# The opening of a fused four-layer graph kernel: bias point first, three constant semaphores, squares' sums moved to ScalarE, shorter logarithms, four plain fp32 tiles

## The chip, the cores and the metric

The kernel runs on one core of a Trainium2 chip. The metric is the device time of one execution in microseconds (us). One execution was also profiled; its span is counted from its first to its last instruction.

## The reference

Four graph layers follow each other on x (4096 x 128) with one dense 4096 x 4096 matrix adj. The change lies in what comes ahead of the first product with adj, in the first layer (hyperbolic):

```
h   = relu(layernorm(x))
mx  = h @ W.T
res = tanh(|mx| / |h| * artanh(|h|)) * mx / |mx|        # then clipped to the ball
b   = tanh(|bias|) * bias / |bias|                      # the bias point, clipped to the ball
m   = mobius_add(res, b)      # a*mx + c*b, with a and c for each row from |res|^2, res.b and |b|^2
xt  = artanh(|m|) * m / |m|
s   = adj @ xt                                          # the first sweep
...
```

Each layer then multiplies by adj once or twice (fp32 in, fp32 accumulation). The output is x after the fourth layer, 4096 x 128.

## The kernel before

The core holds x as 32 tiles of 128 rows. A product with adj is done in two half-sweeps of 32 tiles each; there are 14 half-sweeps (`SWEEPS`). A tile is 128 x 2048 of adj (1 MB), loaded from HBM into one of four slots (`raw`); five tiles are kept on the chip (`kept`, tiles 4, 9 and 14 of the first half, 4 and 9 of the second).

Most tiles are split: ScalarE rounds the tile to `hi` (`hi_part`, L601, in the sweeps whose row or column sums are wanted with the sum as a by-product), VectorE forms `lo = raw - hi` (`lo_part`, L836), both engines split four operand tiles at a time (`split_group`, L740 and L1113), and TensorE adds up three products in fp32r, four matmuls each: x_hi*lo, x_hi*hi and x_lo*hi (L1314). There are two slots for `lo`, four for `hi`. Tiles listed in `WHOLE` for a half-sweep are multiplied as they are, in plain fp32 (four matmuls, which the profile counts as eight), and need no split; a sweep with sums still rounds them for the sums, and the product waits for that.

The load queue (SyncE) reuses the slot of a split tile when its `lo` is there, and that of a plain tile when its product is done (`tile_done`). Each engine's program is written out by hand in order; engines meet on counting semaphores, one step counter for each of VectorE, ScalarE and TensorE (`did` counts a step up, `wait` waits for a named one).

The opening (`enter()` on each engine, tiles in two halves of 16): VectorE takes the statistics of x (L796 to L804), ScalarE the root (L622) and normalises with ReLU (L625), TensorE transposes (L1218), VectorE copies back (L863), TensorE multiplies by W (L1223), and both engines build sums of squares and of products with the bias point: `hh`, the squares of h (VectorE, L864 and L785), `mx_sq`, the squares of mx (ScalarE, L543, sixteen instructions each followed by a read of the sum), `mb`, mx times the bias point (VectorE, L869 and L785). The bias point (`bias_point`, L609 to L615 and L842 to L849) was computed between the two halves' `mx_sq`. Then VectorE walks through some 70 steps on 128 x 32 numbers, from `floor` (L872) over `h_clip`, artanh, `arg2`, ScalarE's tanh, `m_guard` (L905), ScalarE's root `m_norm` (L646), `m_floor` (L908), a second artanh to `c_out` (L914). ScalarE scales the bias for each row (`cb`, L652, 32 tiles), and VectorE writes the operand (`out0`, `out1`, L920, 16 tiles each). The names `w(i)`, `v(i)` and `bb` are small buffers.

## Time and profile before

| what | value |
|---|---|
| median of three runs | 1833.33 us (1831.38 to 1835.13) |
| span of the profiled execution, the one time recorded for it | 1834.5 us |
| TensorE busy | 1641.8 us, 89% of the span |
| VectorE busy | 1494.4 us, 81% |
| ScalarE busy | 1214.9 us, 66% |
| from HBM | 457.90 MB, 252 GB/s over the span |

The shares are means over all stages; the change lies in the first 80 us, where another engine is the last one in turn.

### The profile page before, as it was taken

Reading aid. Unit: us, or ns where it says so; the run is one execution under the profiler, and the core shown is the slowest. Engines: PE = TensorE matmul, PEld = TensorE weight load, DVE = VectorE, ACT = ScalarE, POOL = GpSimd, SP = SyncE. Lnnn points to the kernel's source line nnn. Section 1 sums busy time; section 2 is a strip of 40 time slices with the busy share of each in tenths; the row PEclk is TensorE's granted clock in tenths of the full one; section 3 lists DMA queues with packets and bytes.
Section 4 is the critical chain, followed back from the end, with each engine's and each line's share of the span. In section 5 each row is a group of like instructions: output and inputs, shape, how many; then the busy total and the mean of one; then the engine's idle time right before and its main releaser. Section 6 shows DMA issues by size and latency. Waiting matters only on the chain.

```text
span 1834.5 us, 21153 instructions
## 1 busy us (share of the span) xinstructions
PE 1641.8 (89%) x6904; PEld 1259.7 (69%) x6904; DVE 1494.4 (81%) x1302; ACT 1214.9 (66%) x1348; POOL 197.6 (11%) x155
## 2 busy tenths in 40 slices
PE   3399898999999999999999999998889999785786
PEld 2277676777887777787776777775667667463565
DVE  7787888878888888888887888876999999674565
ACT  6678877777777778777667776755545555374564
POOL 0000000000000000000000000000000000288884
PEclk8699999999999999999999999998999999898988
DMA  5298895989797989998888888952001221586684
GB/s 176 93 351 340 318 379 211 372 297 379 277 382 293 379 304 355 333 378 325 332 316 315 327 301 319 347 201 92 1 6 52 78 77 51 180 304 215 216 288 137
DMA packets 76603, 463.08 MB, mean 252 GB/s; under 512 B 9328, under 2 KB 18928, under 8 KB 22000
## 3 DMA queue, kind: packets, MB, share of 16 engines
q1 hardware_dynamic: 72432, 453.73, 66.9%
q0 software_dynamic: 4096, 8.40, 1.4%
q8 instruction: 41, 0.67, 0.2%
q14 instruction: 34, 0.28, 0.0%
HBM read 457.90 MB, written 4.19 MB: 252 GB/s over the span
## 4 chain that ended last, share of the span: by engine, by line
PE 55%; DVE 15%; POOL 8%; DMA 8%; ACT 7%; issue 6%; SPq 1%; ACTq 0%; DVEq 0%; POOLq 0%
PE ps L1314 40%; POOL operand L1180 8%; DVE lo L836 5%; DMA raw<-adj_t 5%; ACT hi L604 3%; PE ps L1273 2%; PE ps L1207 2%; PE ps L1276 2%; PE ps L1274 2%; PE ps L1275 2%; DVE top L1091 2%; PE ps L1257 2%; DMA operand<-rows,near_at 2%; DVE top_at L1094 1%; ACT operand L532 1%
## 5 line engine op out<-in xcount | busy, mean ns | idle before, releaser
L836 DVE TENSOR_TENSOR lo<-raw,hi 128x2048 fp32r<-128x2048 f32 x393 | 898.5, 2291 | 190.1 <-PE ps L1314 112.7
L1314 PE MATMUL ps<-hi,split_x 128*128 128x512 f32 x3280 | 826.1, 395 | 0.0
L1314 PEld LDWEIGHTS ps<-hi,split_x 128*128 128x128 f32 x3280 | 626.0, 191 | 137.4
L604 ACT CAST hi<-raw 128x2048 fp32r<-128x2048 f32 x274 | 520.9, 1911 | 190.3 <-DMA raw<-adj_t 174.6
L1314 PE MATMUL ps<-lo,split_x 128*128 128x512 f32 x1640 | 470.0, 409 | 125.5 <-DVE lo L836 76.2
L1314 PEld LDWEIGHTS ps<-lo,split_x 128*128 128x128 f32 x1640 | 293.7, 191 | 239.4 <-issue 94.0
L601 ACT ACTIVATE hi<-raw 128x2048 fp32r<-128x2048 f32 x123 | 235.7, 1917 | 70.1 <-DMA raw<-adj 35.1
L1180 POOL DMA_INDIRECT operand<-rows,near_at x128 | 185.6, 1450 | 135.2 <-DMA rows<-operand 96.5
L1153 POOL CAST split_x<-hi 128x512 fp32r (+1 forms) x16 | 9.3, 612 | 1345.5 <-DVE hi L1038 1242.2
L1273 PE MATMUL ps<-lo,two_rows 128*128 128x512 f32 x256 | 110.8, 433 | 26.9 <-ACT work L713 18.7
L713 ACT ACTIVATE operand<-ps,neg_sq 128x1024 f32<-128x1024 f32 x64 | 71.2, 1117 | 95.9 <-PE ps L1276 88.7
L1276 PE MATMUL ps<-hi,split_x 128*128 128x512 f32 x256 | 104.6, 409 | 0.0
L1274 PE MATMUL ps<-hi,split_x 128*128 128x512 f32 x256 | 104.3, 407 | 0.0
L1275 PE MATMUL ps<-hi,split_x 128*128 128x512 f32 x256 | 103.9, 406 | 0.0
L713 ACT ACTIVATE work<-ps,neg_sq 128x1024 f32<-128x1024 f32 x64 | 70.2, 1111 | 44.4 <-PE ps L1276 41.3
L666 ACT ACTIVATE operand<-operand,near_w 128x128 f32<-128x128 f32 x128 | 40.9, 391 | 87.2 <-DMA operand<-rows,near_at 87.2
L1091 DVE MAX8 top<-operand 128x8 f32<-128x4096 f32 x16 | 70.8, 4427 | 17.5 <-ACT operand L713 15.8
L1273 PEld LDWEIGHTS ps<-lo,two_rows 128*128 128x128 f32 x256 | 50.4, 197 | 48.4 <-ACT work L713 25.7
L1113 DVE TENSOR_TENSOR split_x<-operand,split_x 128x512 fp32r<-128x512 f32 x108 | 74.1, 686 | 0.9 <-issue 0.5
L1091 DVE MAX8 top<-work 128x8 f32<-128x4096 f32 x16 | 70.6, 4414 | 3.9 <-ACT work L713 3.9
L1094 DVE FIND_INDEX8 top_at<-top,work 128x8 uint32<-128x4096 f32 x16 | 70.7, 4419 | 0.0
L1094 DVE FIND_INDEX8 top_at<-top,operand 128x8 uint32<-128x4096 f32 x16 | 70.7, 4419 | 0.0
(204 smaller groups left out, 1117.2 us busy)
## 6 DMA issues: line engine op xcount, KB each, us to landing
raw<-adj_t SPq DMA_DIRECT2D x357, 1024.0 KB, 5.5
raw<-adj SPq DMA_DIRECT2D x64, 1024.0 KB, 5.3
kept<-adj_t SPq DMA_DIRECT2D x5, 1024.0 KB, 8.4
rows<-operand SPq DMA_DIRECT2D x8, 256.0 KB, 2.5
operand<-rows,near_at POOLq DMA_INDIRECT x128
out<-res SPq DMA_DIRECT2D x8, 256.0 KB, 4.8
weight_ident<-eye SPq DMA_DIRECT2D x1, 64.0 KB, 7.0
weight_ball<-w_ball_t SPq DMA_DIRECT2D x1, 64.0 KB, 3.9
```

The costliest lines, as they stand in the source:

```text
L601: nc.scalar.activation(hi[:, n % HI, :], tile, ACT.Identity, accum_out=sums[:, half, bass.ds(t + BODY * i, 1)]).then_inc(hi_ready, 1)
L604: nc.scalar.copy(hi[:, n % HI, :], tile).then_inc(hi_ready, 1)
L713: nc.scalar.activation(dist[k % 2][:, c * 2 * BANK:(c + 1) * 2 * BANK], ps[:, 4 + c % 2 * 2:6 + c % 2 * 2, :].rearrange("p b n -> p (b n)" ...
L836: nc.vector.tensor_tensor(lo[:, n % LO, :], loaded(s, t), hi[:, n_hi % HI, :].bitcast(F32), ALU.subtract).then_inc(lo_ready, 1)
L1091: nc.vector.max(top[:, g % 2, r, :], dist[k % 2][:, :]).then_inc(ranked, 1)
L1094: nc.vector.max_index(top_at[:, g % 2, r, :], top[:, g % 2, r, :], dist[k % 2][:, :]).then_inc(ranked, 1)
L1180: nc.gpsimd.indirect_dma_start(near_rows[:, k % GROUP, t, :], None, rows_dram, bass.IndirectOffsetOnAxis(ap=near_at[:, k, t:t + 1], axis=0 ...
L1273: nc.tensor.matmul(bank, two_rows[:], sq_row[:, cols], start=True, stop=False)
L1274: nc.tensor.matmul(bank, z_lo, zT[:, 0, cols], start=False, stop=False)
L1275: nc.tensor.matmul(bank, z_hi, zT[:, 1, cols], start=False, stop=False)
L1276: ins = nc.tensor.matmul(bank, z_hi, zT[:, 0, cols], start=False, stop=True)
L1314: ins = nc.tensor.matmul(ps[:, 4 * half + b, :], w, tile[:, b * BANK:(b + 1) * BANK], start=(t == 0 and j == 0), stop=True, skip_group_che ...
```

## The change

Five things are altered, all ahead of the first half-sweep or in its first tiles.

- The bias vector is the first transfer, and the constants arrive on three semaphores: the bias, the two matrices that the opening needs, and the rest. `bias_point()` stands at the beginning of `enter()` on both engines.
- The squares of h in the second half are summed by ScalarE (`hh1`), between its two `mx_sq` passes.
- artanh takes the logarithms of 1+u and 1-u on ScalarE and subtracts them, where VectorE formed (1+u)/(1-u) and ScalarE took one logarithm.
- The first four tiles of the first half-sweep are plain fp32 (`WHOLE[0]`); the two splits that VectorE made ahead of the half-sweep are gone.
- ScalarE rounds tile 2 ahead of `cb` and tile 3 between the halves of `cb`; `cb` counts a step for each quarter, and `out` follows by quarters.

```diff
--- before.py
+++ after.py
@@ -40,7 +40,7 @@
 PEELED = 16
 LOOPS = (NK - PEELED) // BODY
 EARLY = 12
-AHEAD_HI, AHEAD_LO = 4, 2
+AHEAD_HI = 4
 RAW, HI, LO = 4, 4, 2
 KEPT = ((4, 9, 14), (4, 9))
 QUARTER = HK // 4
@@ -68,7 +68,7 @@
 
 
 
-WHOLE = [(), (1, 8, 9, 10), (7, 10), (4,), (), (4, 7), (4,),
+WHOLE = [(0, 1, 2, 3), (1, 8, 9, 10), (7, 10), (4,), (), (4, 7), (4,),
          (), (4,), (4, 7, 9), (5, 9), (2, 4), range(PEELED), (3, 4, 7, 9)]
 for _s in range(NS):
     assert _s == LAST or all(t < PEELED - RAW - 1 for t in WHOLE[_s])
@@ -81,21 +81,23 @@
-ARTANH_V = ["plus", "minus", "inv", "ratio", "sq", "p1", "p2", "p3", "p4", "small", "gap", "pick", "artanh"]
+ARTANH_V = ["sq", "p1", "p2", "p3", "p4", "small", "logs", "gap", "pick", "artanh"]
...
@@ -317,8 +319,8 @@
         raw_in = [sem(f"raw_in{i}") for i in range(RAW)]
         kept_in = {at: sem(f"kept_in{at[0]}_{at[1]}") for at in kept_tiles}
         x_in = [sem("x_in0"), sem("x_in1")]
-        const_in = sem("const_in")
-        CONSTS = 11
+        ball_in, mix_in, const_in = sem("ball_in"), sem("mix_in"), sem("const_in")
+        CONSTS = 8
         hi_ready = sem("hi_ready")
         lo_ready = sem("lo_ready")
         tile_done = sem("tile_done")
@@ -416,14 +418,18 @@
 
         @block.sync
         def _(sp):
+            def every_row(src):
+                return src.rearrange("(a f) -> a f", a=1).broadcast_to([P, P])
+
+            sp.dma_start(ball_bias[:], every_row(b_ball)).then_inc(ball_in, 16)
             for h in range(2):
                 sp.dma_start(half_of(res, h), half_of(x.rearrange("(k p) f -> p k f", p=P), h)).then_inc(x_in[h], 16)
-            for name, src in (("ident", eye), ("ball", w_ball_t), ("swish", w_swish), ("in", w_in),
-                              ("out", w_out), ("embed", w_embed), ("last", w_last)):
+            for name, src in (("ident", eye), ("ball", w_ball_t)):
+                sp.dma_start(weights[name][:], src).then_inc(mix_in, 16)
+            for name, src in (("swish", w_swish), ("in", w_in), ("out", w_out), ("embed", w_embed), ("last", w_last)):
                 sp.dma_start(weights[name][:], src).then_inc(const_in, 16)
-            for name, src in (("ball", b_ball), ("swish", b_swish), ("embed", b_embed), ("last", b_last)):
-                sp.dma_start(bias[name][:], src.rearrange("(a f) -> a f", a=1).broadcast_to([P, P])
-                             ).then_inc(const_in, 16)
+            for name, src in (("swish", b_swish), ("embed", b_embed), ("last", b_last)):
+                sp.dma_start(bias[name][:], every_row(src)).then_inc(const_in, 16)
 
             rows_view = rows_dram.rearrange("(k p) f -> p k f", p=P)
 
@@ -605,7 +611,7 @@
 
             def bias_point():
 
-                act.wait_ge(const_in, 16 * CONSTS)
+                act.wait_ge(ball_in, 16)
                 nc.scalar.activation(sink(2)[:, 0:P], ball_bias[:], ACT.Square, accum_out=bb[:, 0:1]).then_inc(setup_a, 1)
                 act.wait_ge(setup_a, 1)
                 nc.scalar.activation(bb[:, 1:2], bb[:, 0:1], ACT.Sqrt).then_inc(setup_a, 1)
@@ -615,8 +621,14 @@
                 nc.scalar.activation(sink(3)[:, 0:P], ball_bias[:], ACT.Square, accum_out=bb[:, 6:7]).then_inc(setup_a, 1)
                 act.wait_ge(setup_a, 4)
 
+            def logs(u, pre):
+
+                nc.scalar.activation(w(18), u, ACT.Ln, bias=1.0)
+                did(0, pre + "ln", nc.scalar.activation(w(19), u, ACT.Ln, bias=1.0, scale=-1.0))
+
             def enter():
 
+                bias_point()
                 for h in range(2):
                     wait(act, "v", 0, f"vareps{h}")
                     did(0, f"std{h}", nc.scalar.activation(half_of(w(6), h), half_of(w(5), h), ACT.Sqrt))
@@ -629,14 +641,15 @@
                 steps.own()
                 for h in range(2):
                     if h == 1:
-                        bias_point()
+                        for _ in square_sums(0, "hh1", by_tile(sink(2)), half_of(rows, 1), half_of(w(9), 1)):
+                            pass
                     for _ in square_sums(0, f"mx_sq{h}", by_tile(sink(h)), nat(h), half_of(w(10), h), repeat(0),
                                          lambda q: wait(act, "p", 0, f"mx_{q}{h}")):
                         pass
-                wait(act, "v", 0, "hh_sum1")
+                wait(act, "v", 0, "hh_sum0")
                 did(0, "norms", nc.scalar.activation(sm[:, 11:13, :], sm[:, 9:11, :], ACT.Sqrt))
-                wait(act, "v", 0, "h_ratio")
-                did(0, "h_ln", nc.scalar.activation(w(19), w(18), ACT.Ln))
+                wait(act, "v", 0, "h_clip")
+                logs(w(14), "h_")
                 wait(act, "v", 0, "arg2")
                 did(0, "tanh", nc.scalar.activation(w(27), w(26), ACT.Tanh))
 
@@ -644,16 +657,18 @@
                 hi_part(0, 1)
                 wait(act, "v", 0, "m_guard")
                 did(0, "m_norm", nc.scalar.activation(w(11), w(9), ACT.Sqrt))
-                wait(act, "v", 0, "m_ratio")
-                did(0, "m_ln", nc.scalar.activation(w(19), w(18), ACT.Ln))
+                wait(act, "v", 0, "m_clip")
+                logs(w(14), "m_")
+                hi_part(0, 2)
                 wait(act, "v", 0, "c_out")
                 for h in range(2):
                     for k in range(h * HK, (h + 1) * HK):
                         ins = nc.scalar.activation(by_tile(flat2(work))[:, k, :], ball_bias[:], ACT.Copy,
                                                    scale=sm[:, 32, k:k + 1])
-                    did(0, f"cb{h}", ins)
-                hi_part(0, 2)
-                hi_part(0, 3)
+                        if k % QUARTER == QUARTER - 1:
+                            did(0, f"cb_{k % HK // QUARTER}{h}", ins)
+                    if h == 0:
+                        hi_part(0, 3)
 
             enter()
 
@@ -813,10 +828,6 @@
 
             def artanh(e, pre, u, dst):
 
-                did(e, pre + "plus", nc.vector.tensor_scalar(w(15), u, 1.0, None, ALU.add))
-                did(e, pre + "minus", nc.vector.tensor_scalar(w(16), u, -1.0, 1.0, ALU.mult, ALU.add))
-                did(e, pre + "inv", nc.vector.reciprocal(w(17), w(16)))
-                did(e, pre + "ratio", nc.vector.tensor_tensor(w(18), w(15), w(17), ALU.mult))
                 did(e, pre + "sq", nc.vector.tensor_tensor(w(20), u, u, ALU.mult))
                 did(e, pre + "p1", nc.vector.tensor_scalar(w(21), w(20), 1.0 / 7, 1.0 / 5, ALU.mult, ALU.add))
                 did(e, pre + "p2", nc.vector.tensor_tensor(w(21), w(21), w(20), ALU.mult))
@@ -824,6 +835,7 @@
                 did(e, pre + "p4", nc.vector.scalar_tensor_tensor(w(21), w(21), 1.0, u, ALU.add, ALU.mult))
                 did(e, pre + "small", nc.vector.tensor_scalar(w(22), u, 0.1, None, ALU.is_lt))
                 wait(dve, "a", e, pre + "ln")
+                did(e, pre + "logs", nc.vector.tensor_tensor(w(19), w(18), w(19), ALU.subtract))
                 did(e, pre + "gap", nc.vector.scalar_tensor_tensor(w(23), w(19), -0.5, w(21), ALU.mult, ALU.add))
                 did(e, pre + "pick", nc.vector.tensor_tensor(w(23), w(23), w(22), ALU.mult))
                 did(e, pre + "artanh", nc.vector.scalar_tensor_tensor(dst, w(19), 0.5, w(23), ALU.mult, ALU.add))
@@ -852,6 +864,7 @@
 
             def enter():
 
+                bias_point()
                 for h in range(2):
                     dve.wait_ge(x_in[h], 16)
                     for _ in norm_stats(0, range(h * HK, (h + 1) * HK), lambda i: half_of(w(i), h), iter(()), str(h)):
@@ -861,9 +874,9 @@
                     for q, cols in enumerate(BANKS):
                         wait(dve, "p", 0, f"hT_{q}{h}")
                         did(0, f"hT_{q}{h}", nc.vector.tensor_copy(work[:, h, cols], acc(h)[:, cols]))
-                    did(0, f"hh{h}", nc.vector.tensor_tensor(by_tile(pad[h]), half_of(rows, h), half_of(rows, h), ALU.mult))
-                    did(0, f"hh_sum{h}", row_sum(half_of(w(9), h), by_tile(pad[h])))
-                bias_point()
+                    if h == 0:
+                        did(0, "hh0", nc.vector.tensor_tensor(by_tile(pad[0]), half_of(rows, 0), half_of(rows, 0), ALU.mult))
+                        did(0, "hh_sum0", row_sum(half_of(w(9), 0), by_tile(pad[0])))
                 for h in range(2):
                     wait(dve, "a", 0, f"mx_sq{h}")
                     did(0, f"mb{h}", nc.vector.tensor_tensor(by_tile(pad[h]), nat(h), per_feature(ball_bias), ALU.mult))
@@ -903,7 +916,6 @@
                 did(0, "cc", nc.vector.tensor_tensor(w(36), w(32), w(32), ALU.mult))
                 did(0, "m_sum", nc.vector.scalar_tensor_tensor(w(9), w(36), bb[:, 6:7], w(35), ALU.mult, ALU.add))
                 did(0, "m_guard", nc.vector.tensor_scalar(w(9), w(9), 0.0, None, ALU.max))
-                lo_part(0, 0)
                 wait(dve, "a", 0, "m_norm")
                 did(0, "m_floor", nc.vector.tensor_scalar(w(11), w(11), MIN_NORM, None, ALU.max))
                 did(0, "m_clip", nc.vector.tensor_scalar(w(14), w(11), MAX_NORM, None, ALU.min))
@@ -912,10 +924,10 @@
                 did(0, "m_scale", nc.vector.tensor_tensor(w(25), w(25), w(24), ALU.mult))
                 did(0, "a_out", nc.vector.tensor_tensor(w(31), w(31), w(25), ALU.mult))
                 did(0, "c_out", nc.vector.tensor_tensor(w(32), w(32), w(25), ALU.mult))
-                lo_part(0, 1)
                 for h in range(2):
-                    wait(dve, "a", 0, f"cb{h}")
                     for k in range(HK):
+                        if k % QUARTER == 0:
+                            wait(dve, "a", 0, f"cb_{k // QUARTER}{h}")
                         n_ = h * HK + k
                         ins = nc.vector.scalar_tensor_tensor(operand[0][:, n_, :], nat(h)[:, k, :], sm[:, 31, n_:n_ + 1],
                                                              by_tile(flat2(work))[:, n_, :], ALU.mult, ALU.add)
@@ -1117,7 +1129,7 @@
                 for t in range(PEELED):
                     if (s, t // GROUP) in sx_no and t % GROUP == 0:
                         split_group(t // GROUP)
-                    if (s, t) in lo_no and lo_no[s, t] >= AHEAD_LO:
+                    if (s, t) in lo_no:
                         lo_part(s, t)
                     if (s, t) in NEAR_AT:
                         sum_near(NEAR_AT[s, t])
@@ -1210,7 +1222,7 @@
                         steps.did(e, f"nat{k // QUARTER}", ins)
 
 
-            pe.wait_ge(const_in, 16 * CONSTS)
+            pe.wait_ge(mix_in, 32)
             for h in range(2):
                 for q in range(4):
                     wait(pe, "a", 0, f"h_{q}{h}")
@@ -1223,6 +1235,7 @@
                         ins = nc.tensor.matmul(nat(h)[:, k, :], by_tile(work[:, h, :])[:, k, :], weights["ball"][:],
                                                start=True, stop=True)
                     steps.did(0, f"mx_{q}{h}", ins)
+            pe.wait_ge(const_in, 16 * CONSTS)
 
             for s, (mat, half, src, kind) in enumerate(SWEEPS):
                 if s == LAST:
```

The first place is the beginning of ScalarE's program, where the rows of before start with the root of the first statistics. In these rows sm, bb, hi, operand and res are buffers, and a bracket names the semaphores waited for.

```order
L622 ACT_TABLE_LOAD
L622 ACTIVATE sm<-sm 128x16 [waits v_step]
L625 ACTIVATE operand<-res,sm 128x128 [waits v_step]
L625 ACTIVATE operand<-res,sm 128x128 x15
L622 ACTIVATE sm<-sm 128x16 [waits v_step]
```

These are the rows of the change at the same place (its lines have other numbers; L634 is the root, L637 the ReLU).

```order
L615 ACT_TABLE_LOAD
L615 ACTIVATE hi,bb<-ball_bias 128x128 [waits ball_in]
L617 ACT_TABLE_LOAD
L617 ACTIVATE bb<-bb 128x1 [waits setup_a]
L619 ACT_TABLE_LOAD
L619 ACTIVATE bb<-bb 128x1 [waits setup_v]
L621 ACTIVATE hi,bb<-ball_bias 128x128 [waits setup_v]
L634 ACT_TABLE_LOAD [waits v_step]
L634 ACTIVATE sm<-sm 128x16 [waits setup_a]
L637 ACTIVATE operand<-res,sm 128x128 [waits v_step]
```

The bias point's four instructions with three table loads now stand ahead of the root, and the root's own load waits for VectorE's step.

The second place is VectorE around `m_guard` before: the split `lo` stands between `m_guard` (L905) and `m_floor` (L908).

```order
L904 SCALAR_TENSOR_TENSOR sm<-sm,bb 128x32 [waits v_step]
L905 TENSOR_SCALAR sm<-sm 128x32 [waits v_step]
L836 TENSOR_TENSOR lo<-raw,hi 128x2048 [waits hi_ready,v_step]
L908 TENSOR_SCALAR sm<-sm 128x32 [waits a_step]
L909 TENSOR_SCALAR sm<-sm 128x32 [waits v_step]
L816 TENSOR_SCALAR sm<-sm 128x32 [waits v_step]
```

In the change `m_guard` is L918, `m_floor` L920 and `sq` of the second artanh L831.

```order
L917 SCALAR_TENSOR_TENSOR sm<-sm,bb 128x32 [waits v_step]
L918 TENSOR_SCALAR sm<-sm 128x32 [waits v_step]
L920 TENSOR_SCALAR sm<-sm 128x32 [waits a_step,v_step]
L921 TENSOR_SCALAR sm<-sm 128x32 [waits v_step]
L831 TENSOR_TENSOR sm<-sm 128x32 [waits v_step]
```

The split is gone, and the step that waits for ScalarE's root follows `m_guard` directly.

The third place is TensorE at the beginning of the first half-sweep, before.

```order
L1223 MATMUL ps<-weight_ball,work 128x128 x3
L1314 MATMUL ps<-lo,split_x 128x512 [waits hi_ready,lo_ready,sx_lo,v_step]
L1314 MATMUL ps<-lo,split_x 128x512 x3
L1314 MATMUL ps<-hi,split_x 128x512 x8
L1314 MATMUL ps<-lo,split_x 128x512 [waits lo_ready,hi_ready,sx_lo]
```

The same place in the change, where L1327 is the line of the products.

```order
L1235 MATMUL ps<-weight_ball,work 128x128 x3
L1327 MATMUL ps<-raw,operand 128x512 [waits raw_in0,v_step,hi_ready,const_in]
L1327 MATMUL ps<-raw,operand 128x512 x3
L1327 MATMUL ps<-raw,operand 128x512 [waits hi_ready,raw_in1,v_step]
L1327 MATMUL ps<-raw,operand 128x512 x3
```

The first product no longer waits for splits of the tile or of the operand (`lo_ready`, `sx_lo`), but for the raw tile, its rounding and VectorE's step.

## Rows read from the trace of the kernel before

**Rows 1.** The waits of 0 to 150 us: who waited, total us, times, longest.
```profile
PE ps L1314 <- DVE split_x L1113: 45.5, 1, 45.5
```

**Rows 2.** The chain that ended last: start us, length us, what.
```profile
0.82 0.86 SPq L420
...
11.53 5.19 DMA bias_last<-b_last
...
62.69 9.46 ACT work L652 x32
72.25 4.23 DVE operand L920 x16
...
77.33 10.15 PE ps L1314 x36
```

**Rows 3.** DMA issues of 0 to 150 us: count, KB each, median us to landing.
```profile
raw<-adj_t SPq DMA_DIRECT2D x27, 1024.0 KB, 5.4
kept<-adj_t SPq DMA_DIRECT2D x3, 1024.0 KB, 8.4
...
ball_bias<-b_ball SPq DMA_DIRECT2D x1, 64.0 KB, 2.8
```

**Rows 4.** The timeline of ScalarE: start us, us, operation, [idle before it].
```profile
12.78 6.26 ACT L625 ACTIVATE operand<-res,sm 128x128 f32<-128x128 f32 x16 [0.60 <-DVE sm L808]
...
26.03 0.28 ACT L543 ACTIVATE hi<-ps 128x128 fp32r<-128x128 f32 x1
...
30.30 0.31 ACT L609 ACTIVATE hi<-ball_bias 128x128 fp32r<-128x128 f32 x1
...
35.02 0.20 ACT L613 ACTIVATE bb<-bb 128x1 f32<-128x1 f32 x1 [2.78 <-DVE bb L842]
...
40.52 1.28 ACT L637 ACT_TABLE_LOAD   x1
41.81 0.26 ACT L637 ACTIVATE sm<-sm 128x64 f32<-128x64 f32 x1
...
50.10 1.89 ACT L601 ACTIVATE hi<-raw 128x2048 fp32r<-128x2048 f32 x1
```

**Rows 5.** The timeline of VectorE.
```profile
7.44 3.19 DVE L796 BATCH_NORM_STATS2 stats<-res 128x6 f32<-128x128 f32 x16 [7.44 <-DMA res<-x]
...
36.33 2.29 DVE L869 TENSOR_TENSOR operand<-ps,ball_bias 128x2048 f32<-128x2048 f32 x1 [0.52 <-ACT hi L615]
...
45.62 0.20 DVE L872 TENSOR_SCALAR sm<-sm 128x64 f32<-128x64 f32 x1
...
46.06 0.18 DVE L816 TENSOR_SCALAR sm<-sm 128x32 f32<-128x32 f32 x1
...
47.11 0.19 DVE L820 TENSOR_TENSOR sm<-sm 128x32 f32<-128x32 f32 x1
...
50.30 0.18 DVE L881 TENSOR_SCALAR sm<-sm 128x32 f32<-128x32 f32 x1 [0.37 <-ACT sm L641]
...
55.93 2.29 DVE L836 TENSOR_TENSOR lo<-raw,hi 128x2048 fp32r<-128x2048 f32 x1
58.14 0.17 DVE L908 TENSOR_SCALAR sm<-sm 128x32 f32<-128x32 f32 x1
```

**Rows 6.** The timeline of TensorE (a plain tile counts eight records).
```profile
90.44 1.13 PE L1314 MATMUL ps<-lo,split_x 128*128 128x512 f32 x4
...
196.75 3.59 PE L1314 MATMUL ps<-raw,operand 128*128 128x512 f32 x8
200.18 3.60 PE L1314 MATMUL ps<-kept,operand 128*128 128x512 f32 x8
```

**Rows 7.** Two stretches: length, busy PE, PEld, DVE, ACT, POOL, granted clock, DMA share, GB/s.
```profile
80.00:81.00 1.00, 1.00 (x4) 0.79 (x3) 0.00 (x0) 0.00 (x0) 0.00 (x0) 0.58 0.00 0
...
125.00:150.00 25.00, 24.65 (x107) 19.20 (x106) 21.10 (x12) 18.22 (x21) 0.00 (x0) 1.00 0.99 366
```

More of the change, by code:

```diff
@@ L90 @@
         "v": [n + "0" for n in NORM_V] + [n + "1" for n in NORM_V]
-        + [f"{n}{h}" for h in range(2) for n in ("hT_0", "hT_1", "hT_2", "hT_3", "hh", "hh_sum")] + ["mb0", "mb_sum0", "mb1", "mb_sum1", "floor", "h_clip"]
+        + ["hT_00", "hT_10", "hT_20", "hT_30", "hh0", "hh_sum0", "hT_01", "hT_11", "hT_21", "hT_31"]
+        + ["mb0", "mb_sum0", "mb1", "mb_sum1", "floor", "h_clip"]
         + ["h_" + n for n in ARTANH_V]
@@ L97 @@
         "a": ["std0", "h_00", "h_10", "h_20", "h_30", "std1", "h_01", "h_11", "h_21", "h_31",
-              "mx_sq0", "mx_sq1", "norms", "h_ln", "tanh", "m_norm", "m_ln", "cb0", "cb1"],
+              "mx_sq0", "hh1", "mx_sq1", "norms", "h_ln", "tanh", "m_norm", "m_ln"]
+        + [f"cb_{q}{h}" for h in range(2) for q in range(4)],
         "p": [f"{n}_{q}{h}" for h in range(2) for n in ("hT", "mx") for q in range(4)]},
```

## The prediction

> **What bounds the kernel now.** I read the waits of the opening first, then the chain that ends last, then the opening engine by engine. Of the span's 1834.5 us the changed code covers only the beginning, up to the first product. The waits say that TensorE stood idle for one stretch of 45.5 us there, and what ended it was the split of the operand [rows 1]. In the chain that stretch is one serial walk: DMA issue, setup, small VectorE steps, then 9.46 us of ScalarE scaling the bias (`cb`), 4.23 us of VectorE writing the second half's operand, and at 77.33 the first product [rows 2]. Behind 77.33 TensorE runs nearly without a gap, so whatever moves the first product moves the rest of the kernel, unless the tiles cannot follow. The question is therefore when tile 4, the first one that is treated alike in both kernels, starts: before, at 90.44 [rows 6].
>
> **The start, part by part.** I follow the chain and give the new time of each milestone.
>
> *Bias first.* VectorE now handles the bias point ahead of the statistics, so these wait for both x and the bias point. The first issue stands at 0.82 [rows 2]; a bias transfer lands in 2.8 us [rows 3], so about 3.6. Then ScalarE's chain: square and sum (0.43 as from 30.30), a table load (1.28), the root (0.2), a table load for tanh (1.28), and from tanh to the release 35.02 to 36.33 = 1.31 [rows 4, 5]: 3.6 + 4.55 = 8.2. The old order paid one of these loads; in the new one square, root and tanh each find another table, as the order shows. x had come at 7.44 [rows 5] and is now queued behind the bias, about 0.5 later: 8.0. I take 8.3 for the first statistics. Bounds: 7.9 (the bias is no obstacle), and 10.6 if the bias takes the 5.2 us that the last constant took [rows 2].
>
> *A table load on the chain.* The order shows that the root table's load before `std0` carries the wait for `vareps0`, where before the load stood at the program's start and waited for nothing. So 1.28 [rows 4] is exposed. From the statistics' start to the first ReLU before: 12.78 - 7.44 = 5.34; now 5.34 + 1.28 = 6.62, so the first ReLU stands at 14.9 to 15.0. I use 15.0, a loss of 2.2.
>
> *Earlier constants.* TensorE's transposes need the first four ReLUs (15.0 + 1.6 = 16.6), so releasing them from the last constant, which landed at 11.53 + 5.19 = 16.7 [rows 2], is worth nothing: VectorE copies them only after the second half's shift, a ReLU block later. If that cover were gone it would be worth some 5 us, the time between the two early constants and 16.7.
>
> *Second squares' sums on ScalarE.* ScalarE from the first ReLU to the first square took 26.03 - 12.78 = 13.25, and one pass of sixteen squares 30.30 - 26.03 = 4.27 [rows 4]. Now three passes follow each other: 15.0 + 13.25 + 3 x 4.27 = 41.1. VectorE is rid of 4.65 us (two of the four instructions from 36.33 to 45.62 [rows 5] were of this size and kind) and of the bias point, but its second `mb` waits for the last pass of squares. It starts at 41.2 and with its sum takes 4.65: `floor` starts at 45.8, against 45.62 before. The work taken off VectorE has become a wait for ScalarE; the load of the root table at 40.52 disappears behind it. Reading SBUF in place of PSUM may cost between 0.25 and 0.31 a square, 4.0 to 4.9 for a pass; I keep 4.27.
>
> *Shorter logarithms.* Four instructions go, 47.11 - 46.06 = 1.05, and one of 0.22 comes (two such steps took 46.06 - 45.62 = 0.44) [rows 5]: -0.83, twice. The second logarithm on ScalarE lies beside VectorE's six polynomial steps (1.3 us), the table load of the first beside the `mb` pass. The second time the load follows `m_norm` directly and load plus two logarithms (1.28 + 0.45) end where the polynomial does; I count nothing for it, at most 0.3. From `floor` to `m_guard`'s end before: 55.93 - 45.62 = 10.31; now 9.48, so 55.3.
>
> *Splits taken out.* `lo` of tile 0 (2.29 at 55.93 [rows 5]) covered the trip to ScalarE for `m_norm`. Without it the trip shows, as at 50.30, where 0.37 were idle: `m_floor` at 55.3 + 0.37 = 55.65, against 58.14. From there to `cb` before: 62.69 - 58.14 = 4.55 [rows 2, 5], now 3.72: 59.4. ScalarE's rounding of tile 2 (1.89 [rows 4] plus the read of its sum) fits between the logarithms' end at 57.3 and 59.3. The split of tile 1 lay under `cb` and frees nothing.
>
> *Quarters and the first product.* `cb` takes 9.46 / 32 = 0.296 a tile [rows 2]; sixteen end at 64.1, and VectorE follows by quarters, so that only one quarter, 4.23 / 4 = 1.06, is left: `out0` at 65.3. Plain tiles need no split, so TensorE starts at 65.4 in place of 77.33: 11.9 earlier. Rounding tile 3 ends by 66.1, long before that tile's turn.
>
> *Four plain tiles.* A plain tile takes 200.18 - 196.75 = 3.43 [rows 6]. The granted clock was half until about 80.8 [rows 7], 3.5 us after the first product; I take the same, so 1.75 are lost again. 4 x 3.43 + 1.75 = 15.5, where before the four took 90.44 - 77.33 = 13.1. Tile 4 starts at 65.4 + 15.5 = 80.9: **9.5 us earlier** than 90.44. Its rounding and split, after the second `cb` (70.8) and `out1` (71.9), end by 76.
>
> **What must follow.** A plain tile gives its slot back when its product is done, not when its split is. The loads of tiles 5 to 8 thus leave at 70.5, 74.0, 77.4 and 80.9; with 5.4 us to land [rows 3] tile 8 is there at 86.3. TensorE wants it at 80.9 + 4 x 2.75 = 91.9; rounding and split (1.99 + 2.29) need it by 87.6. So 1.3 us are to spare, and tiles 9 to 14 keep about 1. I count nothing. The extra register steps on TensorE's queue in later loops are issued ahead; nothing.
>
> **The sum**, in us gained: -0.2 up to `floor` (2.2 lost at the start, 2.0 won back), 0.83 for the first logarithm, 1.9 for the split taken out ahead of `m_floor`, 0.83 for the second logarithm, 8.6 from `cb` to the first product (77.33 - 62.69 = 14.64 becomes 6.0), -2.4 for plain tiles: 9.5 in all. Against the profiled span 1834.5 that is 1825.0; the median of the runs shown is 1833.33, 1.2 lower, and gives **1823.8**.
>
> **Rivals.**
> *Transfers set the pace.* For it: near the end of the half-sweep the DMA engines were 0.99 busy at 366 GB/s [rows 7], 2.87 us a tile against TensorE's 2.77, and a kept tile took 8.4 to land [rows 3]. With 8.4 tile 8 lands at 89.3, 1.7 late, and the backlog is never made up. Against: TensorE was busy for 24.65 us of those same 25 [rows 7], so the transfers kept up. 1.7 lost, up to 2.5: 1826.
> *Table switches cost more than their row.* Three are exposed in the opening and one before the second logarithms. At two loads' length each, 2.57, that is 3 x 1.28 + 1.2 = 5.0 lost: 1828.8. Against it: the load at 40.52 ends at 41.80 and the root starts at 41.81 [rows 4]. The Trainium skill (ScalarE: Activation LUTs, What ACT_TABLE_LOAD costs) puts a drain of about 1380 ns on top of the load for every switch, which speaks against this change; by that rule the time would be 1829. The row at 41.81 shows no such drain.
> *The second half still holds the first product.* If TensorE's wait counted up to `out1` (71.9), tile 4 would start at 87.4, 3.0 ahead: 1830.3. The order shows a wait for a VectorE step there, and the code names `out0`.
> *Slower: the low clock stays.* If plain products leave the granted clock at half, each us there costs half a us. The gain of 9.5 is gone when the rise comes at 88 in place of 69, and by 98 the time is 1838. For it: the clock had risen on split products [rows 7]; against: plain ones ran at full level at 196.75 [rows 6].
>
> **How the numbers follow.** About 0.2% (3.7 us) is what a measurement of this kernel tells from no change. Forecast 0.74 (1822 to 1825.5, from the bounds of the first statistics and the square pass), transfers 0.13, table switches 0.05, second half 0.04, clock 0.02, anything else 0.02. All but the third, the fourth and half of the rest are faster by more than 3.7: 0.93; within 0.04; slower 0.03. The range goes from 1820.5 (a bias that is no obstacle, cheaper squares, and the 2 us by which runs shown lie apart from their median) to 1828, which takes in the transfers' case.
>
> **What would show it.** In the new profile: first statistics at 8.3, a table load between `vareps0` and `std0`, first ReLU at 15.0, `floor` at 45.8 with VectorE idle some 4 us before its second `mb`, `cb` at 59.4, TensorE's first product at 65.4, its clock up near 69, tile 4 near 80.9, and no DMA wait of TensorE before tile 16. The forecast fails if the bias lands late, if a square pass over SBUF is dearer than 4.9, or if tiles 5 to 9 land after their turn.

## The result, and the profile of the changed kernel

The changed kernel took 1821.72 us in the median of four runs (1819.06 to 1827.27), the kernel before 1832.45 us beside it (1831.38 to 1835.13). The ratio is 0.9933, 95% interval [0.991, 0.9956]: of 1833 us, 12.3 us gained, between 8 and 16.5. This ratio is not the quotient of the two medians, which lie 10.7 us apart; the gains below go by the ratio. The forecast was 1823.8, a gain of 9.5, with a range from 1820.5 to 1828. The median 1821.72 lies in it; 0.9933 of 1832.45 is 1820.2, 0.3 us below its low end. So the direction and the order of the milestones were as forecast, and the gain was larger.

The profiled execution of the changed kernel was the longest of the four (1827.27 us, span 1825.5), so its span is no measure of the gain; its milestones are. The one long wait of TensorE in the opening is still there, for another step, as the waits of 0 to 150 us show (who waited, total us, times, longest):

```profile
PE ps L1327 <- DVE operand L932: 32.1, 1, 32.1
...
ACT hi L607 <- DMA raw<-adj_t: 20.8, 22, 3.1
...
DVE operand L882 <- ACT hi L549: 4.7, 2, 4.5
ACT L634 <- DVE sm L819: 4.6, 1, 4.6
```

TensorE waited 45.5 us for a split of the operand [rows 1]; now it waits 32.1 us for `out0`, the operand itself. The wait began at 66.27 - 32.10 = 34.17, where that of before (45.47 unrounded) began at 77.33 - 45.47 = 31.86: the products with W, ahead of it, end 2.3 later, which is the loss at the start. ScalarE's timeline shows the new order at the start (start us, length us, operation, [idle before it <- what ended it]):

```profile
3.86 0.31 ACT L615 ACTIVATE hi<-ball_bias 128x128 fp32r<-128x128 f32 x1 [1.82 <-DMA ball_bias<-b_ball]
...
4.28 1.28 ACT L617 ACT_TABLE_LOAD   x1
5.57 0.20 ACT L617 ACTIVATE bb<-bb 128x1 f32<-128x1 f32 x1
5.79 1.28 ACT L619 ACT_TABLE_LOAD   x1
...
12.97 1.28 ACT L634 ACT_TABLE_LOAD   x1 [4.65 <-DVE sm L819]
14.26 0.21 ACT L634 ACTIVATE sm<-sm 128x16 f32<-128x16 f32 x1
15.08 1.26 ACT L637 ACTIVATE operand<-res,sm 128x128 f32<-128x128 f32 x3 [0.60 <-DVE sm L823]
...
32.60 0.31 ACT L549 ACTIVATE hi<-operand 128x128 fp32r<-128x128 f32 x1
...
37.42 0.28 ACT L549 ACTIVATE hi<-ps 128x128 fp32r<-128x128 f32 x1
...
56.12 1.28 ACT L626 ACT_TABLE_LOAD   x1
...
59.94 0.40 ACT L666 ACTIVATE work<-ball_bias,sm 128x128 f32<-128x128 f32 x1 [0.29 <-DVE sm L926]
```

The reader sees the load at 12.97 behind a wait: ScalarE was idle for 4.65 us until VectorE's step came, and only then loaded the table, so 1.28 us lie bare, as forecast. The first ReLU stands at 15.08 (before 12.78, [rows 4]). The moved squares run from 32.60 to 37.42. On VectorE:

```profile
8.41 0.68 DVE L811 BATCH_NORM_STATS2 stats<-res 128x6 f32<-128x128 f32 x3 [0.52 <-ACT hi L621]
...
41.75 2.29 DVE L882 TENSOR_TENSOR operand<-ps,ball_bias 128x2048 f32<-128x2048 f32 x1 [4.47 <-ACT hi L549]
44.08 2.29 DVE L800 TENSOR_REDUCE sm<-operand 128x16 f32<-128x2048 f32 x1
46.40 0.20 DVE L885 TENSOR_SCALAR sm<-sm 128x64 f32<-128x64 f32 x1
...
56.21 0.18 DVE L920 TENSOR_SCALAR sm<-sm 128x32 f32<-128x32 f32 x1 [0.37 <-ACT sm L659]
```

VectorE is idle for 4.47 us ahead of its second `mb` and reaches `floor` at 46.40, later than before (45.62, [rows 5]): up to here the change has lost 0.8. `m_floor` at 56.21 stood at 58.14. TensorE, and its granted clock around the first products (stretch, length, busy PE, PEld, DVE, ACT, POOL, clock, DMA share, GB/s):

```profile
66.27 16.34 PE L1327 MATMUL ps<-raw,operand 128*128 128x512 f32 x32 [32.10 <-DVE operand L932]
82.04 1.49 PE L1327 MATMUL ps<-lo,split_x 128*128 128x512 f32 x4
...
146.45 1.20 PE L1327 MATMUL ps<-lo,split_x 128*128 128x512 f32 x4 [0.32 <-DVE lo L848]
```

```profile
68.00:71.00 3.00, 3.00 (x5) 1.33 (x4) 2.96 (x12) 3.00 (x12) 0.00 (x0) 0.50 0.00 0
71.00:72.00 1.00, 1.00 (x3) 0.39 (x3) 0.96 (x5) 0.80 (x2) 0.00 (x0) 0.98 0.00 0
```

Tile 4 starts at 82.04, 8.4 us ahead of 90.44 [rows 6]. I call this difference the lead. TensorE has no wait at all from there to 146.45, and that one is 0.32 us.

### The profile page after: what moved, and what is told of

Same layout as the page of the kernel before. It is cut to its first block, busy times and chain, and to the rows that moved or that the text cites. A ratio compares the mean times of both kernels' runs of the same rounds, so it can differ in the third digit from the quotient of the medians.

```text
span 1825.5 us, 21145 instructions
## 1 busy us (share of the span) xinstructions
PE 1643.1 (90%) x6888; PEld 1255.8 (69%) x6888; DVE 1480.4 (81%) x1289; ACT 1220.9 (67%) x1382; POOL 198.6 (11%) x155
## 4 chain that ended last, share of the span: by engine, by line
PE 54%; DVE 15%; POOL 8%; DMA 8%; ACT 8%; issue 6%; ACTq 0%; DVEq 0%; SPq 0%; POOLq 0%
PE ps L1327 40%; POOL operand L1192 8%; DVE lo L848 6%; DMA raw<-adj_t 5%; DVE top L1103 2%; PE ps L1286 2%; ACT hi L610 2%; PE ps L1219 2%; PE ps L1289 2%; PE ps L1287 2%; PE ps L1288 2%; PE ps L1270 2%; DVE top_at L1106 2%; DMA raw<-adj 2%; DMA operand<-rows,near_at 1%
## 5 line engine op out<-in xcount | busy, mean ns | idle before, releaser
L848 DVE TENSOR_TENSOR lo<-raw,hi 128x2048 fp32r<-128x2048 f32 x389 | 889.6, 2291 | 191.8 <-PE ps L1327 103.7
L1327 PE MATMUL ps<-hi,split_x 128*128 128x512 f32 x3248 | 819.6, 395 | 0.0
L1327 PEld LDWEIGHTS ps<-hi,split_x 128*128 128x128 f32 x3248 | 620.6, 191 | 136.3
L1327 PE MATMUL ps<-lo,split_x 128*128 128x512 f32 x1624 | 464.4, 408 | 78.0 <-DVE lo L848 74.7
L1327 PEld LDWEIGHTS ps<-lo,split_x 128*128 128x128 f32 x1624 | 292.2, 190 | 190.5 <-issue 81.5
L1327 PE MATMUL ps<-raw,operand 128*128 128x512 f32 x160 | 76.0, 626 | 41.6 <-DVE operand L932 32.1
L1327 PEld LDWEIGHTS ps<-raw,operand 128*128 128x128 f32 x160 | 32.0, 202 | 78.3 <-issue 77.5
```

What stands on the lines that cost most here:

```text
L848: nc.vector.tensor_tensor(lo[:, n % LO, :], loaded(s, t), hi[:, n_hi % HI, :].bitcast(F32), ALU.subtract).then_inc(lo_ready, 1)
L1327: ins = nc.tensor.matmul(ps[:, 4 * half + b, :], w, tile[:, b * BANK:(b + 1) * BANK], start=(t == 0 and j == 0), stop=True, skip_group_che ...
```

## The experiments

Theory A in the expectations is the prediction's: a change in the opening is worth what it does to the start of TensorE's work, and the parts are worth what their rows say. What stood against it each time stands in the expectation, and what became of it behind the runs. All kernels are versions of the changed one but for the two that are said to start from the kernel before. Gain is (1 - ratio) x 1833 us.

| run | lead of tile 4, us | ratio [95%] | gain, us |
|---|---|---|---|
| changed, first comparison | 8.4 | 0.9933 [0.9910, 0.9956] | 12.3 |
| e1_again | 9.4 | 0.9929 [0.9906, 0.9952] | 13.0 |
| e11_again_2 | 7.9 | 0.9934 [0.9911, 0.9956] | 12.1 |
| e17_again_3 | 9.4 | 0.9938 [0.9914, 0.9962] | 11.4 |
| e2_swap | 13.4 | 0.9897 [0.9878, 0.9915] | 18.9 |
| e8_swap_preload | 14.2 | 0.9928 [0.9898, 0.9958] | 13.2 |
| e10_swap_preload_2 | 14.0 | 0.9915 [0.9898, 0.9933] | 15.6 |
| e18_preload | 10.3 | 0.9933 [0.9909, 0.9956] | 12.3 |
| e9_squares_on_vector | 8.6 | 0.9943 [0.9923, 0.9964] | 10.4 |
| e7_bias_late | 7.4 | 0.9956 [0.9934, 0.9977] | 8.1 |
| e3_split_tiles | 2.3 | 0.9995 [0.9980, 1.0011] | 0.9 |
| e4_plain_only | 4.4 | 0.9984 [0.9966, 1.0003] | 2.9 |
| e13_delay_1 | 7.6 | 0.9971 [0.9949, 0.9992] | 5.3 |
| e14_delay_2 | 5.7 | 0.9969 [0.9947, 0.9991] | 5.7 |
| e15_delay_3 | 2.7 | 0.9992 [0.9973, 1.0011] | 1.5 |
| e16_delay_4 | 0.9 | 0.9998 [0.9974, 1.0022] | 0.4 |
| e6_delayed (five copies) | -0.2 | 0.9998 [0.9977, 1.0019] | 0.4 |
| e5_before_again | 0.1 | 0.9988 [0.9964, 1.0012] | 2.2 |

**The parts, one at a time.** First the changed kernel again, and the two square passes in the other order, so that VectorE's second `mb` no longer stands behind the moved pass:

> The changed kernel, unaltered, for more runs and a second trace. Theory A (the time follows the start of tile 4, which stood 8.4 us earlier in the first trace): tile 4 at 82.0 again, gain 8 to 9.5 us, the rest of the 11 us seen is scatter of later stages between runs. Theory B (something behind the first half-sweep also got faster): gain 11 us or more again, and the lead at the ends of the later half-sweeps grows above 8.4 in both traces at the same place.

> The changed kernel with ScalarE's square pass over mx of the second half ahead of the pass over h (hh1). Theory A with the wait for ScalarE as what the moved squares cost: VectorE's second mb starts at 37.3 instead of 41.75, floor at 42.1 instead of 46.4 (now held by the pass over h), first product at 62.0, tile 4 at 77.7, time 4.3 us below the changed kernel. Rival (the transfers of tiles 5 to 9 hold the half-sweep from there on): first product at 62.0 too, but the ends of the half-sweep move by less than 2 us.

```diff
-              "mx_sq0", "hh1", "mx_sq1", "norms",
+              "mx_sq0", "mx_sq1", "hh1", "norms",
...
-                    if h == 1:
-                        for _ in square_sums(0, "hh1", ...
+                for _ in square_sums(0, "hh1", ...      # behind the loop over h
```

VectorE's timeline with the swap:

```profile
37.37 2.29 DVE L881 TENSOR_TENSOR operand<-ps,ball_bias 128x2048 f32<-128x2048 f32 x1
39.70 2.29 DVE L799 TENSOR_REDUCE sm<-operand 128x16 f32<-128x2048 f32 x1
42.11 0.20 DVE L884 TENSOR_SCALAR sm<-sm 128x64 f32<-128x64 f32 x1
```

The idle time ahead of the second `mb` is gone, `floor` comes 4.29 earlier (42.11 against 46.40), and TensorE starts at 61.82. The wait that the change made (4.47) is thus real and worth nearly its whole length. The rival, transfers that hold the half-sweep, falls: the first plain tile of the second half-sweep, here in the changed kernel and in e2, comes 4.7 earlier too.

```profile
166.76 3.60 PE L1327 MATMUL ps<-raw,operand 128*128 128x512 f32 x8
```

```profile
162.02 3.60 PE L1326 MATMUL ps<-raw,operand 128*128 128x512 f32 x8
```

Next, tiles 0 to 3 split again with everything else kept, and the plain tiles alone on top of the kernel before:

> The changed kernel with the first four tiles split again and VectorE's two splits at their old places. Theory A: the split ahead of m_floor costs 1.9 us again, the first product waits for out1 and the operand's split (75.2), the four tiles take 13.1 us: tile 4 at 88.3, 6.3 us above the changed kernel and about 2 below the kernel before. Rival (plain tiles bring nothing, as their later slots and longer products eat the earlier start): within 1.5 us of the changed kernel.

> The kernel before with the four plain tiles alone (and without the two splits ahead). Theory A: m_floor at 56.3, cb at 60.8, out0 at 69.8 (it waits for all sixteen cb tiles), first product at 69.9, tile 4 at 85.7: 4.8 us below the kernel before. Rival (plain tiles bring nothing without the rest): within 1.5 us of the kernel before.

```diff
-WHOLE = [(0, 1, 2, 3), (1, 8, 9, 10), ...
+WHOLE = [(), (1, 8, 9, 10), ...                 # e3; e4 is the reverse, on the kernel before
...
+                lo_part(0, 0)                   # e3, behind m_guard
+                lo_part(0, 1)                   # e3, behind c_out
```

TensorE in e3, whose first product waits for a split again, and VectorE, where this split stands behind the second half's operand (`out1`, L934):

```profile
69.84 4.56 DVE L934 SCALAR_TENSOR_TENSOR operand<-ps,sm,work 128x128 f32<-128x128 f32 x16 [1.52 <-ACT work L666]
74.43 0.69 DVE L1127 TENSOR_TENSOR split_x<-operand,split_x 128x512 fp32r<-128x512 f32 x1
...
75.33 2.04 PE L1329 MATMUL ps<-lo,split_x 128*128 128x512 f32 x4 [40.98 <-DVE split_x L1127]
...
88.14 1.15 PE L1329 MATMUL ps<-lo,split_x 128*128 128x512 f32 x4
```

Without the plain tiles the lead is 2.3 and no gain can be told; with them alone it is 4.4 (first product at 70.12, tile 4 at 86.01), and the time does not tell that from nothing (2.9, interval from -0.5 to 6.2). By the start of tile 4 the four plain tiles are worth 6.1 (88.14 - 82.04) with the rest and 4.4 without: the second half's operand is waited for only where tiles are split, so what shortens the first half's way pays in full only with plain tiles. Then the bias point back at its old place, and the moved squares back on VectorE:

> The changed kernel with the bias point back between ScalarE's passes of squares, as before (its transfer stays first). Theory A: no table load before the first root, first ReLU at 13.2 instead of 15.08, but 3.3 us of bias point between the passes: VectorE's second mb at 43.2, floor at 47.8 instead of 46.4, tile 4 and the time 1.4 us later than the changed kernel's. Rival (the loss of 2.3 us at the start is what counts): 1 to 2 us faster than the changed kernel.

> The changed kernel with the second half's squares of h back on VectorE (product and sum), the rest unaltered. Theory A: ScalarE's second pass over mx ends at 36.9 and VectorE is the last one instead, copies to 32.5, squares to 37.1, two mb of 4.65: floor at 46.4 as in the changed kernel, tile 4 within 0.3 us of it, so the move was worth nothing. Rival (the move gained the 4.65 us that it takes off VectorE): floor and tile 4 4 to 5 us later than in the changed kernel.

```diff
-                bias_point()                    # e7: ahead of the statistics
+                        bias_point()            # e7: between the passes of squares
...
-                    if h == 1:                  # e9
-                        for _ in square_sums(0, "hh1", ...
+                    did(0, f"hh{h}", nc.vector.tensor_tensor(by_tile(pad[h]), ...
+                    did(0, f"hh_sum{h}", row_sum(half_of(w(9), h), by_tile(pad[h])))
```

`floor` in e7 and in e9, on VectorE:

```profile
43.21 2.29 DVE L882 TENSOR_TENSOR operand<-ps,ball_bias 128x2048 f32<-128x2048 f32 x1 [4.49 <-ACT hi L549]
...
47.86 0.20 DVE L885 TENSOR_SCALAR sm<-sm 128x64 f32<-128x64 f32 x1
```

```profile
41.72 2.29 DVE L878 TENSOR_TENSOR operand<-ps,ball_bias 128x2048 f32<-128x2048 f32 x1
44.04 2.29 DVE L797 TENSOR_REDUCE sm<-operand 128x16 f32<-128x2048 f32 x1
46.36 0.20 DVE L881 TENSOR_SCALAR sm<-sm 128x64 f32<-128x64 f32 x1
```

The bias point first is worth 1.46 at `floor` (47.86 - 46.40), so the rival of e7 falls. The move of the squares is worth nothing, and the rival of e9 falls: VectorE with the work in it reaches `floor` at 46.36, and without it, waiting for ScalarE, at 46.40. The old logarithms, in one profiled run:

> The changed kernel with the old artanh (ratio on VectorE, one logarithm), one look at the trace only. Theory A: each artanh 0.83 longer, cb at 61.6 instead of 59.94, first product at 67.9. Rival (ScalarE's second logarithm and its table load had become the bound): cb at less than 0.5 later.

```diff
-ARTANH_V = ["sq", "p1", ..., "small", "logs", "gap", "pick", "artanh"]
+ARTANH_V = ["plus", "minus", "inv", "ratio", "sq", "p1", ..., "small", "gap", "pick", "artanh"]
```

`cb` came at 61.62, 1.68 later than 59.94 (2 x 0.83 = 1.66 by the rows of before). The run took 1829.76 us.

Two parts were not taken out by themselves. For the quarters of `cb` there is e4, which has the plain tiles without them: from `cb` (60.91) to the first product it took 9.2 us, with the quarters 6.3 (59.94 to 66.27). Of the semaphores, that of the bias is what lets the bias point come first. The one of the two matrices gained nothing that the trace of the changed kernel shows: the last constant was issued at 11.7 and landed 5.2 us later, at 16.9, and the first transpose started at 16.87, when the first four ReLUs were done; VectorE copied only from 22.04 on.

**The bare table load.** One more root on ScalarE of a column that nothing reads, right behind the bias point, with the swap (twice) and without it:

> The swap of the square passes plus one root of a spare number right behind the bias point, so that the root's table is loaded while VectorE takes its statistics. Theory A: no table load between vareps0 and std0, first ReLU at 13.8 instead of 15.08, floor at 40.8, first product at 60.6, tile 4 at 75.8: 1.3 us below the swap alone, 15 below the kernel before. Rival (a table switch costs more than its 1.28, which then shows as a gain above 2 us).

> The swap of the passes and the early root once more, for more runs of the version that starts earliest: tile 4 at 76.2 again, 14 us ahead of the kernel before; time 14 us below it within the scatter of 4 us.

> The changed kernel with one more root on ScalarE of a column that nothing reads, right behind the bias point, so that the table for the variance's root is loaded while the statistics run. Nothing of the reference is left out. Both theories: first ReLU at 13.8, floor at 45.1, first product at 65.0, tile 4 at 80.0 to 81.2, about 1.3 earlier than in the changed kernel, so 9.9 ahead of before. Theory C: gain 9.9, ratio 0.9946. Theory D: 14, ratio 0.9924.

```diff
+                nc.scalar.activation(bb[:, 7:8], bb[:, 6:7], ACT.Sqrt)
```

ScalarE in e18:

```profile
8.42 1.28 ACT L632 ACT_TABLE_LOAD   x1
9.71 0.20 ACT L632 ACTIVATE bb<-bb 128x1 f32<-128x1 f32 x1
13.00 0.22 ACT L635 ACTIVATE sm<-sm 128x16 f32<-128x16 f32 x1 [3.08 <-DVE sm L820]
13.81 6.27 ACT L638 ACTIVATE operand<-res,sm 128x128 f32<-128x128 f32 x16 [0.60 <-DVE sm L824]
```

The load now lies beside the statistics; the first ReLU comes at 13.81 in place of 15.08, 1.27 earlier, which is the load's own 1.28 and no more. `floor` came at 45.17, and with the swap at 40.74 (42.11 without the extra root). With the swap and the early load the first product starts at 60.45 and the lead is 14.2 and 14.0. Both versions with the swap beat the changed kernel's mean lead of 8.8 by 4.6 to 5.4 us, and they beat it in the median where they ran beside it (swap 1819.51 against 1822.36, swap and early load 1821.64 against 1826.44); which of the two is the faster, the ratios (0.9897; 0.9928, 0.9915) leave open.

**Does the time follow the start?** The changed kernel's gain stayed above its lead in every comparison. The same program was therefore started later, by one to five copies of 128x2048 on ScalarE ahead of `cb` (the expectation of one copy means this place by "the second capacitor's store"), and the kernel before was compared with itself:

> The changed kernel with five copies of 128x2048 on ScalarE ahead of cb, 9.7 us of idle work, each waited for; the rest is the changed kernel. Theory A (the time follows the start of tile 4): cb at 69.3, first product at 75.6, tile 4 at 91.2, time of the kernel before within 3 us. Theory B (the changed program gains some 4 us behind the opening whatever its start): 3 to 5 us below the kernel before although tile 4 starts later than there.

> The kernel before, unaltered, as if it were a change: a measure of what the comparison can tell and a second trace of it. Theory A: ratio 1.000 with an interval of about 0.002, first product at 77.3 and tile 4 at 90.4 as in the first trace. Theory B (the ranking stage is slower in this kernel than in the changed one by its program): the 32 rankings span 305 us again with some ten long steps of 10.8 us, against 299 to 302 in the traces of the changed kernel and of the swap. Rival to B: the number of long steps differs from trace to trace of one kernel.

> The changed kernel with one copy of 128x2048 on ScalarE ahead of the second capacitor's store, 1.92 us by the row of five (9.60). Work: nothing of the reference is left out. Both theories: the copy's end, so cb, at 61.5, first product at 68.1, tile 4 at 84.0, so 6.5 ahead of before. Theory C (the time follows the lead one for one, and what three comparisons gave beyond it is chance): gain 6.5 against before, ratio 0.9965. Theory D (a stage later on, the rankings, is shorter by an amount that grows evenly with the lead): 6.5 times 12.5/8.6, 9.4, ratio 0.9949, and the ranking stage at about 303.5. Theory E (that stage jumps between two lengths, at some start): 6.5 + 3.9 = 10.4, ratio 0.9943, ranking stage 302 to 303.

> Two such copies, 3.84 us. Both theories: cb at 63.4, first product at 70.0, tile 4 at 85.9, so 4.6 ahead. Theory C: gain 4.6, ratio 0.9975. Theory D: 6.7, ratio 0.9964, ranking stage at about 304. Theory E: 8.5 (ranking stage 302 to 303, ratio 0.9954) or 4.6 (305.7, 0.9975), by the side of the jump on which it lies.

> Three such copies, 5.76 us. Both theories: cb at 65.4, first product at 71.9, tile 4 at 87.8, so 2.7 ahead. Theory C: gain 2.7, ratio 0.9985. Theory D: 3.9, ratio 0.9979, ranking stage at about 304.7. Theory E: 6.6 (302 to 303, ratio 0.9964) or 2.7 (305.7, 0.9985).

> Four such copies, 7.68 us. Both theories: cb at 67.3, first product at 73.8, tile 4 at 89.7, so 0.8 ahead. Theory C: gain 0.8, ratio 0.9996. Theory D: 1.2, ratio 0.9994, ranking stage at about 305.3. Theory E: 4.7 (302 to 303, ratio 0.9974) or 0.8 (305.7, 0.9996).

```diff
+                for i in range(5):              # 1, 2, 3, 4 in e13 to e16
+                    nc.scalar.copy(sink(3), flat(half_of(res, 0))).then_inc(setup_a, 1)
+                    act.wait_ge(setup_a, 5 + i)
                 wait(act, "v", 0, "c_out")
```

ScalarE in e6; the row of five copies is the dose:

```profile
59.59 9.60 ACT L664 CAST hi<-res 128x2048 fp32r<-128x2048 f32 x5
69.23 2.15 ACT L669 ACTIVATE work<-ball_bias,sm 128x128 f32<-128x128 f32 x7
```

With five copies, 9.60 us of them, `cb` comes 9.29 later, and the program with all its other edits gains nothing (ratio 0.9998). At the four starts between, the gains 5.3, 5.7, 1.5 and 0.4 lie within 2.3 of the leads 7.6, 5.7, 2.7 and 0.9. So the gain hangs on the start, and theory B of e6 falls.

The theories B (of e5), D and E name a stage near the end as the place of what goes beyond the lead: the ranking stage, 32 top-8 searches on VectorE. It would be shorter in the changed program whatever its start (B), or the shorter the greater the lead (D), or shorter from some lead on (E). Its first and last search, from which I count its length, in the changed kernel and in the kernel before:

```profile
1258.61 4.43 DVE L1103 MAX8 top<-operand 128x8 f32<-128x4096 f32 x1 [8.80 <-ACT operand L728]
...
1561.06 4.41 DVE L1103 MAX8 top<-work 128x8 f32<-128x4096 f32 x1
```

```profile
1264.66 4.43 DVE L1091 MAX8 top<-operand 128x8 f32<-128x4096 f32 x1 [9.09 <-ACT operand L713]
...
1570.23 4.41 DVE L1091 MAX8 top<-work 128x8 f32<-128x4096 f32 x1
```

These are 302.5 and 305.6 us. The kernel before took 305.9 in its second trace (e5), the changed kernel 302.0, 303.7 and 303.5 in its others, as B has it. Against the program as the cause stands e6: delayed by five copies, the changed kernel took 305.7. With four, three, two and one copies it took 300.8, 305.6, 303.8 and 305.7, where D had 305.3, 304.7, 304 and 303.5. First and last search in e16 (lead 0.9) and in e12 (7.6):

```profile
1260.01 4.43 DVE L1106 MAX8 top<-operand 128x8 f32<-128x4096 f32 x1 [8.27 <-ACT operand L731]
...
1560.78 4.41 DVE L1106 MAX8 top<-work 128x8 f32<-128x4096 f32 x1
```

```profile
1259.35 4.43 DVE L1106 MAX8 top<-operand 128x8 f32<-128x4096 f32 x1 [8.15 <-ACT operand L728]
...
1565.36 4.41 DVE L1106 MAX8 top<-work 128x8 f32<-128x4096 f32 x1
```

With a lead of 0.9 the stage took 300.8 us, with one of 7.6 it took 306.0, the opposite of D. All 20 traces, parted at a lead that I chose after seeing them, nevertheless show a difference, nearer to E:

| lead, us | traces | ranking stage, us | tile 4 to the end, mean us | gain less lead, mean us |
|---|---|---|---|---|
| 7.9 and more | 9 | 299.2 to 303.7, mean 301.8 | 1740.5 | 2.6 (9 comparisons) |
| less | 11 | 305.2 to 306.9 but for 303.8 (e14) and 300.8 (e16), mean 305.3 | 1742.8 | -0.4 (9 comparisons) |

The means differ by 3.5 us in the stage (standard error 0.8) and by 2.3 from tile 4 to the end (standard error 1.8). From tile 4 to the first search both groups took 1175.1 in the mean. So E is not refuted, but e16 contradicts it, and why the stage should be shorter after an earlier start no run shows. One more comparison of the changed kernel followed:

> The changed kernel unaltered, once more. Both theories: tile 4 at 81.0 to 82.5, so 7.9 to 9.4 ahead of before. Theory C (one for one with the lead, the rest chance): gain 8.6, ratio 0.9953. Theory D (three comparisons with 12 to 13 were no chance: something later in the kernel gives 4 us more at this start): gain 12.5, ratio 0.9932.

Its gain is 11.4, between C's 8.6 and D's 12.5 and nearer to the latter; its interval reaches from 7.0 to 15.8 and holds both. Over all 18 comparisons the gain per us of lead, as sum of lead x gain over sum of lead squared, is 1.17 (standard error 0.06, if the comparisons were independent; those beside the same runs of the kernel before are not), and the gains lie 2.1 us (standard deviation) about that line, as much as the intervals of single comparisons (about 4 us to each side) allow by themselves.

## Why the prediction missed

*The milestones.* First statistics 8.41 (forecast 8.3), a bare load between `vareps0` and `std0` (seen, 12.97), first ReLU 15.08 (15.0), VectorE idle ahead of its second `mb` for 4.47 (some 4), `floor` 46.40 (45.8), `m_floor` 56.21 (55.65), `cb` 59.94 (59.4), first product 66.27 (65.4), tile 4 at 82.04 (80.9).

*The terms that were mis-sized.* The moved square pass read SBUF and took 37.42 - 32.60 = 4.82 where 4.27 was put in, which is the 0.6 that every milestone from `floor` on is late (the bounds 4.0 to 4.9 hold it). From `cb` to the first product it took 6.3 in place of 6.0: the sixteen tiles 4.78, the last quarter 1.14, and 0.38 of issue ahead of the first product. So the first product was 0.9 late, in four traces of the changed kernel 66.15 to 66.27.

*Four plain tiles.* They took 15.77, 14.86, 16.32 and 14.87 in the four traces, forecast 15.5. The time at which the granted clock reached its upper level decides which: in e1 the clock was 0.50 at 68 to 69 us and 0.96 at 69 to 70, in the first trace it was 0.50 until 71. The lead is 7.9 to 9.4, in the mean 8.8: 9.5 less the 0.8 or 0.9 of the first product, in sum well within what was forecast.

*What must follow.* TensorE did not wait for a tile. ScalarE waited for tiles 5 to 8 (3.1, 1.5, 1.4 and 1.0 us), but a tile was there early enough for its split. The rival in which transfers set the pace falls, as does the one in which the second half holds the first product (TensorE's wait ends on `operand`, L932) and the one in which the low clock stays.

*Table switches.* The rival gave them twice their row. The first ReLU moved by 1.27 when one of them was covered, and the root at 5.57 follows the load of 4.28 + 1.28 at once. The Trainium skill (ScalarE: Activation LUTs, What ACT_TABLE_LOAD costs) adds a drain of about 1380 ns to each switch; where ScalarE stood ready, these rows show none, so the measurement decides for 1.28.

*The step that failed* is the last one, from the lead to the time: "whatever moves the first product moves the rest of the kernel", with a low end that allowed for "the 2 us by which runs shown lie apart from their median". The lead was 8.4 in the first trace, 1.1 under the forecast, and the time moved by 12.3. Two things are wrong in the step. The scatter was taken from three runs. The kernel before has since run 112 times beside other kernels in the five later comparisons: it took 1826.0 to 1845.4 us, with a standard deviation of 4.5. The interval of one comparison is 4.2 us to each side, so even an exact lead of 8.8 could have come out between some 4.6 and 13. And every stage behind tile 4 was put at no change, for the one reason that TensorE has few gaps there. The changed kernel came out above its lead in all four comparisons, by 12.2 - 8.8 = 3.4 in the mean, where four intervals of 4.2 to each side leave about 2.1. By the means of all single runs, each against the kernel before of the same comparison (whose means differ from comparison to comparison, 1833.8 to 1837.0 in the later five), the gain was 10.4, 12.7, 11.8 and 11.3, 11.5 in the mean with a standard error of about 1, which is 2.7 above the lead.

*What stays open* is where these 2 to 3 us come from, if they are there. From tile 4 to the end of the span the kernel before took 1744.1 and 1738.3, the changed one 1743.5, 1736.0, 1743.7 and 1742.9, in the mean 1741.2 and 1741.5: no difference, but traces of one kernel lie up to 7.7 us apart there, so six cannot show one of 2 or 3. Of the stretches ahead of the rankings, in them and behind them, the six part cleanly in the rankings alone, 305.6 and 305.9 against 302.0 to 303.7, 2.8 in the mean, and the 20 traces point there too. That a program delayed by one copy loses the excess at once (5.3 with a lead of 7.6) fits: its ranking stage took 305.7. The trace of e16 speaks against it, and for chance. Runs without a trace don't tell where they spend their time, so it isn't settled.

## What to carry to other kernels

Cost an opening as one chain of milestones: kernels changed in single steps were foretold to within 0.6 us at `floor` and `cb` that way. Work moved off one engine is worth nothing if a consumer on that engine then waits as long for it elsewhere; order the moved pass behind the one that is waited for (here 4.3 us) or leave it. Before a range is given, ask how far single runs of the same kernel lie apart, since three runs can hide a standard deviation of 4.5 us. And read a stage from every trace that there is: e16 and e12 by themselves say the opposite of the twenty.

## What the runs showed of the hardware

- A table load can inherit the wait of the instruction that it serves, and is then bare (12.97, 1.28 us after 4.65 us of idleness); a root that nothing reads, issued earlier, hides it.
- Squares with their sums over 128x128 took 0.30 us each from SBUF (4.82 for sixteen) and 0.27 from PSUM (4.27 [rows 4], 37.42 to 41.68).
- The bias transfer, issued ahead of x, delayed x: the statistics began at 7.44 before [rows 5] (7.39 and 7.52 in e5 and e4), and at 7.97 in e7, where they wait for x alone and the bias is still issued first.
- The ranking stage took between 299.2 (e2) and 306.9 us (e7) in traces of nearly the same program, and two traces of one kernel differ by up to 7.7 us from tile 4 to the end.
